# A graph layer's kernel in which ScalarE, too, fetches seven sender tiles row by row

**Profile.** How to read it: one execution, slowest core, us unless ns; L and a number is a source line. 1 busy time by engine, 2 the same in 40 slices (tenths; PEclk the granted TensorE clock), 3 DMA queues, 4 the chain that set the end, 5 groups by cost and what they waited for, 6 DMA issues and landing times.

```text
span 1513.5 us, 29011 instructions
## 1 busy us (share of the span) xinstructions
PE 914.6 (60%) x6210; PEld 868.5 (57%) x6210; DVE 695.6 (46%) x2916; ACT 539.7 (36%) x1416; POOL 987.7 (65%) x799
## 2 busy tenths in 40 slices
PE   1466647756755574567536746557764775565893
PEld 1366646756655573567435646546653665555793
DVE  1754324446445454536424634443642653453474
ACT  1523222324433342334323432424433343243363
POOL 6467776776766677556746757656675675765676
PEclk7777876977876786778867777776876786776897
DMA  4477665333443344234334424333423433333444
GB/s 118 121 168 160 154 147 101 65 62 55 85 104 59 54 107 85 43 86 81 65 73 82 79 69 91 77 55 77 101 42 76 100 62 72 86 78 81 98 75 81
DMA packets 84583, 131.48 MB, mean 87 GB/s; under 512 B 17151, under 2 KB 68868, under 8 KB 83178
## 3 DMA queue, kind: packets, MB, share of 16 engines
q0 software_dynamic: 68528, 50.71, 25.4%
q1 hardware_dynamic: 15242, 77.95, 15.6%
q10 hardware_dynamic: 687, 1.39, 0.3%
HBM read 78.34 MB, written 77.24 MB: 103 GB/s over the span
## 4 chain that ended last, share of the span: by engine, by line
SPq 28%; issue 25%; PE 18%; another core or an unknown queue 14%; DVE 4%; ACT 4%; DMA 4%; POOL 1%; ACTq 1%; DVEq 1%; POOLq 0%
SPq L428 19%; PE ps_sum L656 5%; PE ps_up L636 4%; SPq L424 3%; PE ps_msg L668 2%; PE ps_wts L643 2%; SPq L414 2%; DMA acc<-msg,index 2%; ACT normed L811 1%; PE ps_hid L622 1%; PE ps_hid L627 1%; DMA out_dram<-normed 1%; SPq L394 1%; PE ps_sT L615 1%
## 5 line engine op out<-in xcount | busy, mean ns | idle before, releaser
L542 POOL DMA_INDIRECT acc<-msg,index x391 | 614.3, 1571 | 384.4 <-issue 317.6
L513 POOL DMA_INDIRECT sender<-in_x_dram,index x382 | 369.9, 968 | 129.6 <-issue 120.2
L1060 DVE TENSOR_TENSOR wts<-ps_wts,bias 128x512 f32<-128x512 f32 x98 | 67.8, 692 | 517.9 <-remote 298.3
L748 ACT COPY sumT<-ps_sum 128x512 f32<-128x512 f32 x196 | 114.9, 586 | 531.4 <-remote 332.9
L643 PE MATMUL ps_wts<-mlp,hid 128*128 128x128 f32 x784 | 129.4, 318 | 239.5 <-ACT hid L786 144.8
L643 PEld LDWEIGHTS ps_wts<-mlp,hid 128*128 128x128 f32 x784 | 115.4, 226 | 246.0 <-ACT hid L786 148.5
L656 PE MATMUL ps_sum<-same,mid 128*128 128x128 f32 x1568 | 244.2, 307 | 0.7 <-DVE mid L1075 0.7
L656 PEld LDWEIGHTS ps_sum<-same,mid 128*128 128x128 f32 x1568 | 239.5, 226 | 8.8 <-DVE mid L1075 0.8
L668 PE MATMUL ps_msg<-outw,sumT 128*128 128x64 f32 x1568 | 205.5, 287 | 39.1 <-ACT sumT L748 24.3
L668 PEld LDWEIGHTS ps_msg<-outw,sumT 128*128 128x128 f32 x1568 | 202.0, 207 | 40.9 <-ACT sumT L748 25.2
L622 PE MATMUL ps_hid<-basisT,mlp 32*128 32x128 f32 x392 | 83.2, 340 | 194.9 <-ACT basisT L766 154.2
(11 more groups left out here) (144 smaller groups left out, 991.9 us busy)
## 6 DMA issues: line engine op xcount, KB each, us to landing
acc<-in_x_dram SPq DMA_DIRECT2D x80, 312.5 KB
total<-acc SPq DMA_DIRECT2D x30, 832.0 KB
out_dram<-normed SPq DMA_DIRECT2D x29, 832.0 KB
by_row<-in_x_dram SPq DMA_DIRECT2D x1152, 0.5 KB
acc<-msg,index POOLq DMA_INDIRECT x391
sender<-in_x_dram,index POOLq DMA_INDIRECT x382
out_dram<-normed ACTq DMA_DIRECT2D x1, 832.0 KB
vec_raw<-in_edge_attr_dram SPq DMA_DIRECT2D x1, 576.0 KB
```

The source lines that it names most:

```text
L513: pool.indirect_dma_start(sender[:, u % SRING, i, :], None, x, bass.IndirectOffsetOnAxis(ap=index[:, u, 0, i:i + 1], axis=0)).then_inc(fet ...
L542: pool.indirect_dma_start(acc, bass.IndirectOffsetOnAxis(ap=index[:, v, 1, i:i + 1], axis=0), msg[:, v % RING, i, :], None, compute_op=ALU.add
L748: act.copy(sumT[:, b, 2 * r:2 * r + 2, :, :], ps_sum[r][:, :, :, :]).then_inc(sum_ready[r], 1)
```

**Timings so far.**

- median of three runs: 1518.01 us (1516.37 to 1525.05)
- profiled execution: 1515.27 us, span 1513.5 us
- busy: PE 914.6, DVE 695.6, ACT 539.7, POOL 987.7 us
- scatters, L542: 391, 614.3 us busy, 384.4 us idle before them
- gathers, L513: 382, 369.9 us busy, 129.6 us idle before them
- message copies L760 done by 303, 850, 1400 us: 17, 53, 87
- scatters issued by 303, 850, 1400 us: 63, 207, 347
- granted clock: 0.76 of full

**Task.**

```python
# x: 50000 x 128; src, dst: 50000 edges, dst sorted; edge_attr_3: 50000 x 3
xs = s @ W_up0 / 32 ** 0.5                      # s = x[:, :32]
xv = einsum('nmc,mk->nkc', v, W_up1) / 32 ** 0.5  # v = x[:, 32:] as 32 x 3
w  = mlp(radial_embedding(edge_weight))         # 8 -> 64 -> 64 -> 4 x 32, silu
ss, vv = xs[src], xv[src]                       # one sender row an edge
mid_s = concat(w0 * ss, w3 * (vv . Y1) / 3 ** 0.5)
mid_v = concat(w1 * ss * Y1, w2 * vv)           # Y1 from edge_attr_3
msg   = segment_sum(mid, dst, 50000)            # scatter-add
out   = concat(msg_s @ W_out0, msg_v @ W_out1) / 64 ** 0.5 / 16
return layernorm(x + out)
```

**Patch.** Seven more tiles, the third of units 24, 35, 46, 57, 68, 79 and 90, are no longer gathered by GpSimd. ScalarE issues their rows: twelve in each of ten units and eight in an eleventh, from 15 units ahead of the tile's own unit to five ahead, placed between the copies for the next unit and the message copy. The numbers of the rows are loaded into registers first, so ScalarE's loop, which ran over pairs of units with a register, is written out. SyncE's nine tiles stay. A gather's wait on one two units earlier now looks back four units where that one isn't gathered.

```diff
-BACK = 2
+BY_ACT = tuple(range(24, UNITS - 4, 11))
+ACT_ROWS_AT = (12, 12, 12, 12, 12, 12, 12, 12, 12, 12, 8)
+ACT_ROWS_AHEAD = 4
...
-        by_row = sb("by_row", [P, ROW_SLOTS, D])
+        by_row = sb("by_row", [P, 2 * ROW_SLOTS, D])
...
+        LANES = ((BY_ROW, G - 1, ROWS_AT), (BY_ACT, G - 2, ACT_ROWS_AT))
...
+        def single_rows(engine, kind, lane, t, k):
+
+            units, i, row_counts = LANES[lane]
+            u = units[t]
+            if k == 0 and t >= ROW_SLOTS:
+                engine.wait_ge(senderT_ps, units[t - ROW_SLOTS] + 1)
+            a, n = sum(row_counts[:k]), row_counts[k]
+            r = UNITS - 1 - (2 + (u - 2) // G * G + i)
+            _, ids = nc.values_load_multi_w_load_instructions(
+                src_raw[r:r + 1, (u - 2) % G, a:a + n], engines=(kind,),
+                min_val=0, max_val=N - 1, skip_runtime_bounds_check_because="src names rows of x")
+            for p in range(n):
+                engine.dma_start(by_row[a + p:a + p + 1, row_slot(u, i), :], x[bass.ds(ids[p], 1), :]
+                                 ).then_inc(row_in[row_slot(u, i)], 16)
...
-                for i in range(G - 1 if u in BY_ROW else G):
-                    if G * u + i == SKIPPED:
+                for i in range(G):
+                    if G * u + i == SKIPPED or lane_of(u, i) is not None:
                         continue
-                    if u >= BACK and G * (u - BACK) + i != SKIPPED:
-                        pool.wait_ge(*fetched(u - BACK - 1 if i == G - 1 and u - BACK in BY_ROW else u - BACK, i))
+                    back = u - 2 if lane_of(u - 2, i) is None else u - 4
+                    if back >= 0 and G * back + i != SKIPPED:
+                        pool.wait_ge(*fetched(back, i))
...
                     turned(u + 1, k + 1, stage_next=not isinstance(u, int) or u + 3 < UNITS)
+                for t, w in enumerate(BY_ACT):
+                    k_now = u - (w - ACT_ROWS_AHEAD - len(ACT_ROWS_AT))
+                    if 0 <= k_now < len(ACT_ROWS_AT):
+                        single_rows(act, mybir.EngineType.Activation, 1, t, k_now)
                 if k >= 1:
                     msg_out(u - 1, k - 1)
...
-            first = RING // 2 + 2
-            for u in range(2 * first):
+            for u in range(2 * NORM_AFTER):
                 unit(u, u)
             act.wait_ge(tables, 1)
-            with act.Fori(first, PAIRS - 2) as j:
-                pair(j, 2 * first)
-            for j in range(PAIRS - 2, PAIRS):
+            act.wait_ge(src_in, 16)
+            for j in range(NORM_AFTER, PAIRS):
                 pair(j, 2 * j)
```

More of the change, by code:

```diff
@@ L73 @@
 assert E <= FULL * ROWE + 3 * P and UNITS % 2 == 0 and LAG + BATCH <= SRING and FIRST >= LAG and (FIRST - 2) % G == 0 and FIRST % 16 == 10 % 16 and UNITS % BATCH == 0 and (UNITS - 2) % G == 0 and UNITS <= P and FULL == UNITS - 1 and FULL >= 96
-assert NORM_AFTER > STATS_AFTER and NORM_AFTER > RING // 2 + 1 and (UNITS - 2) % RING == 0 and CHUNKS % 2 == 0 and PIECES % 2 == 0 and N % PIECE == 0 and N - CHUNK - (CHUNKS - 1) * STEP in range(REST + 1)
+assert NORM_AFTER > STATS_AFTER and (UNITS - 2) % RING == 0 and CHUNKS % 2 == 0 and PIECES % 2 == 0 and N % PIECE == 0 and N - CHUNK - (CHUNKS - 1) * STEP in range(REST + 1)
 def bass_gnn(nc, x, src, dst, edge_vec, edge_len, W_up0, W_up1, w0, b0, w1, b1, w2, b2, W_out0, W_out1, out):
@@ L234, in bass_gnn @@
         gathered = [[sem(f"gathered{b}_{i}") for i in range(G)] for b in range(2)]
-        row_in = [sem(f"row_in{b}") for b in range(ROW_SLOTS)]
+        row_in = [sem(f"row_in{b}") for b in range(2 * ROW_SLOTS)]
         basis_staged = sem("basis_staged")
@@ L327, in slots_done, with lane_of, row_slot @@
             return slot_done[v % 2][i], 16 * (v // 2 + 2 - missing)
+        LANES = ((BY_ROW, G - 1, ROWS_AT), (BY_ACT, G - 2, ACT_ROWS_AT))
+        def lane_of(u, i):
+            for lane, (units, slot, _) in enumerate(LANES):
+                if i == slot and u in units:
+                    return lane
+        def row_slot(u, i):
+            lane = lane_of(u, i)
+            return lane * ROW_SLOTS + LANES[lane][0].index(u) % ROW_SLOTS
         def fetched(u, i):
@@ L332, in fetched @@
                 return slot_done[u][i], 16
[L333 to L336, removed]
+            if lane_of(u, i) is not None:
+                t = LANES[lane_of(u, i)][0].index(u)
+                return row_in[row_slot(u, i)], 16 * P * (t // ROW_SLOTS + 1)
+            skipped = sum(w <= u and w % 2 == u % 2 and lane_of(w, i) is not None for w in range(2, UNITS))
             return gathered[u % 2][i], 16 * (u // 2 - skipped)
+        def single_rows(engine, kind, lane, t, k):
[11 more added lines that the diff above has]
+                                 ).then_inc(row_in[row_slot(u, i)], 16)
         @block.sync
@@ L415, in orders_of @@
                 return [(order // 4, b, (order // 2 if b else order) % 2) for b in range(2)]
[L417 to L429, removed]
             row_groups = [(t, k) for t in range(len(BY_ROW)) for k in range(len(ROWS_AT))]
@@ L436, in some_rows @@
                     if step == 2 * (BY_ROW[t] // 2) - ROWS_AHEAD - len(ROWS_AT) + k:
-                        single_rows(t, k)
+                        single_rows(sp, mybir.EngineType.SP, 0, t, k)
             def pair(j):
@@ L612, in turn @@
                     arrived = sender[:, u % SRING, i, :]
-                    if i == G - 1 and u in BY_ROW:
-                        arrived = by_row[:, BY_ROW.index(u) % ROW_SLOTS, :]
+                    if lane_of(u, i) is not None:
+                        arrived = by_row[:, row_slot(u, i), :]
                     mm = pe.transpose(ps_sT[:, P * i:P * (i + 1)], arrived, ident[:, :])
```

**Predicted.** The prediction took GpSimd, issuing nearly without pause, and the nearly as critical PE, ScalarE and VectorE chain as the bound. 167 us for rows less 9 for gathers and 35 for the loop gave 1518 + 123, about 1640 us, range 1503 to 1780.

**After the run.** The kernel now needs 3.7% more time.

The changed kernel takes 1576.73 us (median of 10 runs, 1566.92 to 1585.61) where the kernel before takes 1518.61 us beside it. The ratio is 1.0372, with a 95% interval of 1.0337 to 1.0406: slower by 58 us. The forecast was 1640 us, so the direction was right, the range of 1503 to 1780 us holds the time, and the size was twice too large.

The account below looks back on a forecast made before the run.

Parts of the forecast that it names:

- The main cause: On ScalarE, 12 rows in each of 77 units, in front of the message copy, were to lengthen the chain: 167 us.
- GpSimd is hardly ahead of its supplier: At the message slots: by 850 us ScalarE had copied 53 messages, GpSimd had scattered about 52 units; slots not full.
- ScalarE hardly ever waits for a slot: On ScalarE: the four message slots are not full, so its chain with PE and VectorE is nearly as critical as GpSimd.
- GpSimd issues nearly without pause: On GpSimd, where the change acts: hardly any idle time between instructions, a gather taking 1.25 us.
- twelve rows at 6.5 us: On ScalarE per unit: about 1.6 us for index loads plus 4.9 us for rows, from SyncE's 2.17 and 0.41 us.
- half of the units with 4.4 us, 167 us: On the chain: 6.5 us of rows less some 2 us idle; 38 units pay, the others may hide it in the stall.
- 9 us off for seven gathers: On GpSimd: seven gathers removed at 1.25 us each, 8.75 us, all the change can win there.
- 35 us off for the loop written out: On ScalarE: the loop's register instructions go, some perhaps in its stall of 7.58 us; an estimated 35 us saved.

**Why the prediction was right in its direction and wrong in its size.**

**The main cause, forecast and shown.** ScalarE issues 12 rows ahead of a message copy. They cost ScalarE's time there, and GpSimd's scatters wait for the message. The trace of the changed kernel has 395.5 us of row issue ahead of the message copies, 5.14 us in each of 77 units, and GpSimd's idle time ahead of the scatters goes from 384.4 to 450.1 us. With the rows replaced by 25 activations, 5.1 us of ScalarE and no DMA, and these seven tiles back on GpSimd, the kernel took 1584.75 us (ratio to the kernel before 1.0426, 1.0356 to 1.0497); the change itself took 1576.73 us (1.0372). With neither rows nor activations, ScalarE's loop only written out (the kernel with the loop alone), it took 1511.7 us. A page of the Trainium skill bears on this: Perfetto Trace Analysis (section DMA Instruction — HWDGE (DVE, Sync)) says that the recorded span of such a DMA is the sequencer's and that it is free for its next instruction only afterwards. The trace agrees: in one unit the last row ends at 684.35 us and the message copy starts at 684.45, though TensorE's last matmul for that message had ended at 679.07.

**The prediction read that GpSimd is hardly ahead of its supplier and that "ScalarE hardly ever waits for a slot": right.** When GpSimd began a unit's scatters, from unit 4 to unit 95 exactly that unit's message was copied and no later one. ScalarE's idle time ahead of the message copy was mostly its wait for TensorE (43.5 us), not for a free slot. "GpSimd issues nearly without pause" was too strong: eight gathers and eight scatters are 25 us of a mean pair of units of 30.59 us.

**It priced twelve rows at 6.5 us: 5.14 us measured.** It took 2.17 us for a load of 16 indices from one row of SyncE's chain, where the median of SyncE's 72 loads is 1.07 us and of ScalarE's 77 is 0.96 us, partly under the normalising in front of them. A row was put at SyncE's 0.41 us; ScalarE's follow each other in 0.37 us.

**It charged half of the units with 4.4 us, 167 us: 135 us measured in the pairs of units that run freely.** A pair is counted here from one second unit's first scatter to the next one's; the 38 pairs from unit 9 to unit 85 are meant, and those under 34 us are called ordinary. Against the kernel with the loop alone, an ordinary pair grew from 28.46 to 32.01 us, and 3.55 x 38 = 135 us. But the picture behind it was too simple. 13 activations, 2.7 us of ScalarE in every one of the 77 units, cost nothing (28.59 us a pair, 1506.51 us against 1511.7), and 25 of them, 5.1 us, cost 3.69 us a pair. With rows only ahead of the first message of each pair the ordinary pair stayed at 28.45 us, with rows only ahead of the second it came to 30.51 us, and both together give 32.01, more than the sum of the parts. So the delay is free ahead of a first message alone, and ahead of a second one up to some 3 us; how the two add up was not worked out.

**It took 9 us off for seven gathers: no such gain can be seen.** GpSimd issues seven gathers fewer (375 against 382), but it stands for the second message of nearly every pair (7.94 us in one of them), so time saved on it only lengthens that wait.

**It took 35 us off for the loop written out: too much.** The 35 us were an estimate that no run shows. By itself the written-out loop brought 14 us (ratio 0.9888, 0.9814 to 0.9962).

**The step that failed is one that was missing: SyncE.** The sum took GpSimd and the chain of the message as what sets the pace of the kernel before, and so added the whole cost of the rows to its time. But in that kernel the mean pair was set by a third engine. SyncE, busy with its own rows, issued its first 26 stores of finished chunks 27.6 to 57.6 us after they were normalised, and ScalarE waited 103.1 us in eight places for the buffer that such a store frees, once behind 25.74 us for 32 rows. Each of the six long pairs (mean 38.80 us) holds one of these waits, and the mean pair took 30.59 us where the ordinary one took 29.05. In the kernel with the loop alone it is seven pairs of 39.20 us, six of them with such a wait, and a mean of 30.44, where the ordinary one takes 28.46. A delay in the chain first uses up this difference. In the changed kernel the chain itself needs 32.01 us, SyncE is on time (stores 0.5 to 3.8 us after the normalising), the waits for stores are gone, and the mean pair is 32.15 us: (32.15 - 30.44) x 38 = 65 us are left of the 135. With rows ahead of the second message only, the chain needs 30.51 us, no pair is long, and the mean is what it was without rows.

The experiment for it: with SyncE's rows taken out of the kernel with the loop alone it fell from 1511.7 us (ratio 0.9888) to 1422.75 us (0.9357) and had no long pair; taken out of the changed kernel they left it at 1567.74 us (ratios 1.0335 against 1.0372, intervals overlapping). So SyncE's lateness costs some 80 us in the one and nothing that can be told in the other.

The terms of the forecast against the traces, from the kernel with the loop alone to the changed one: +135 us for ordinary pairs, and -70 us for long ones (7 x (39.20 - 28.46) - 2 x (34.69 - 32.01)), which leads from 1511.7 to 1577 us. This is an account of where the time went and no second forecast, as all its terms are read from the two traces. The prediction had the first term and not the second, though the row of 103.1 us stood in the profile of the kernel before.

**What stays open.** Some of the 3.55 us may be TensorE's: while ScalarE issues rows, TensorE runs dry (5.41 us until 687.11), and it comes back at a granted clock of 0.50, the lower of its two levels (1.2 GHz), from 686 to 690 us, where at 845 to 850 us of the kernel before it had 1.00. Of the 1568 matmuls of the sums 22% took over 0.35 us in the kernel before and 51% in the changed one, and their mean went from 307 to 349 ns. The mean clock over the whole span does not show it (0.76 before, 0.79 changed). The kernel with 25 activations shows the same (45%, 340 ns), so this follows from ScalarE's time and is no rival to it, but its share wasn't measured. No run kept SyncE's rows and issued the stores ahead of them, either. That the rows act by delaying the stores is therefore read from the times at which the stores start, and not from a run of its own.

**What to carry to other kernels.**

An engine that is busy for only 36% of the time, as ScalarE was before the change, may have little of the rest to sell if it stands in the chain that feeds the bottleneck: look at how far its products are ahead of their use (here one unit at most, in a ring of four), not at its idle share. Then place an idle load of the planned length at the planned spot; here 2.7 us a unit were free and 5.1 us cost 5% against the same kernel without it. And before a cost per round is multiplied out, look for an engine beside the chain that lags behind, such as one that starts its stores long after their data are ready: as long as it sets the mean pace, a delay in the chain is paid only where it goes beyond that pace. Its lag is also the gain that lies open, here some 80 us from taking SyncE's small DMAs out of the way of its stores.

**What the runs showed of the hardware.**

Small DMAs with an index in a register cost their issuing engine 0.37 us each on ScalarE and 0.41 us on SyncE while nothing disturbs them. SyncE slows down while GpSimd issues gathers. Over the whole trace of the kernel before, its rows follow each other in 1.44 us (median of 195) while gathers are issued and for some 5 us after them (80 rows), and in 0.41 us otherwise (823 rows). One stretch of its chain has steps of 0.70 us, one instruction each, from 744 to 758 us, with eight gathers at 743.29 to 753.11 us, and steps of 0.23 us afterwards (start, us, what).

```profile
745.43 0.70 SPq L428
...
748.34 0.70 issue
...
756.95 0.72 issue
...
761.43 0.23 SPq L428
```

This is why SyncE took 25.74 us for 32 rows there. Other engines stand in such stretches too: with gathers from 715.83 to 725.65 us VectorE did nothing for 7.29 us until 728.05, though the matmuls that its next instruction reads had ended at 718.34. Why was not tried.
